# Merging 16-row inverses to 32 with block diagonal weights, in a delta-rule attention kernel on eight cores

### What does this kernel compute?

```python
xn = layernorm(x)                                   # x: (4, 512, 256)
q, k, v = split(silu(causal_conv4(xn @ qkv_w.T)))   # 16 q heads, 4 k and v heads, 128 wide
q, k = l2norm(q) / sqrt(128), l2norm(k)
a, b = exp(log_sigmoid(xn @ gk_w.T) / 16), sigmoid(xn @ b_w.T)
for t in range(512):                                # a scan over the tokens, per head
    S = S * a[t]
    S = S + outer(k[t], (v[t] - k[t] @ S) * b[t])
    o[t] = q[t] @ S
s = (rmsnorm(o) * out_norm_w * silu(xn @ g_w.T)) @ o_w.T
f1, f2 = xn @ ternary(w1).T, xn @ ternary(w2).T
out = x + s * silu((sigmoid(f1) * f2) @ ternary(w3).T)
```

### What was edited?

The merge from 16 to 32 is laid out anew. The 16x16 inverses are turned on ScalarE in the elimination's layout (stage Bt) and stored to two zeroed images in HBM, as 32-wide blocks (`first_d`) and as block diagonals of 64 (`second_d`); each image is then loaded whole (T0, WD). GpSimd spreads the off-diagonal blocks into block diagonal weights (stage Wb). The first product takes 16 matmuls of 128x64 weights per group in place of 64 of 16x16, the second 32 matmuls of 32x64 weights in place of 64 of 16x32. The result comes out transposed: VectorE adds it to the turned blocks over the whole tile and transposes once, where it transposed before the first product, added, and transposed again. The zeroing of DA, X16 and D1 goes; at the start a constant tile is loaded and the two images are zeroed by DMA. All five orders and the PSUM homes are new; the lists of TensorE hold no fillers now, and ScalarE's begins `XT0.0 P0.0 Fsum0.0` in place of `Fsum0.0 XT0.0 Fsum1.0 P0.0` (Fsum: sums of the absolute FFN weights; XT: copy of the transposed input; P: projections).

```diff
     pe="""
-        XT0.0 XT1.0 P0.0 W0.0 P1.0 Fsum0.0 Fsum1.0 P2.0 P3.0 Zlin.0 GR.0 TK.0 P4.0 G0.0 P5.0 Zsum.0 Zrow.0 G1.0 P0.1
...
+        XT0.0 XT1.0 P0.0 Fsum0.0 P1.0 TK.0 GR.0 Fsum1.0 P2.0 P3.0 Zlin.0 P4.0 G0.0 G1.0 Zsum.0 P5.0 Zrow.0 Fsum2.0
...
-                def store_inverses(n, p, _):
+                def store_turned(n, p, _):
+                    wait(sp, C["bt"], n, 1)
+                    wait(sp, C["t0l"], n - 1, 1)
+                    if n == 0:
+                        sp.wait_ge(s_image, 32)
+                    for b in range(4):
+                        dst = first_d.rearrange("(b r) (u t) -> b u r t", b=4, t=32)[b][:, 0:16, 0:16]
+                        sp.dma_start(dst, blkT[32 * b:32 * b + 32:2]).then_inc(C["tst"].sem(n), 16)
+
+                def store_second(n, p, _):
                     wait(sp, C["sub"], n, 2 * STEPS)
-                    wait(sp, C["da"], n - 1, 4)
-                    wait(sp, C["d1"], n - 1, 4)
-                    sp.dma_start(tri_d, blkU[p]).then_inc(C["tuw"].sem(n), 16)
-
-                def place_inverses(n, p, _):
-                    wait(sp, C["tuw"], n, 1)
-                    wait(sp, C["dr"], n - 1, 1)
-                    wait(sp, C["dl"], n - 1, 1)
+                    wait(sp, C["wdl"], n - 1, 2)
                     if n == 0:
-                        sp.wait_ge(s_init, INIT)
+                        sp.wait_ge(s_image, 32)
                     for b in range(4):
-                        src = tri_d.rearrange("(b u) r t -> b r u t", b=4)[b]
-                        sp.dma_start(DA[32 * b:32 * b + 16, :].rearrange("p (u t) -> p u t", t=16), src).then_inc(C["da"].sem(n), 16)
-                    for b in range(4):
-                        src = tri_d.rearrange("(b u a) r t -> a b r u t", a=2, b=4)[1, b]
-                        sp.dma_start(D1[32 * b + 16:32 * b + 32, :].rearrange("p (u t) -> p u t", t=16), src).then_inc(C["d1"].sem(n), 16)
+                        lo = 32 * (b % 2) + 16
+                        dst = second_d.rearrange("(b r) (u t) -> b u r t", b=4, t=64)[b][:, :, lo:lo + 16]
+                        sp.dma_start(dst, blkU[p][32 * b + 1:32 * b + 32:2]).then_inc(C["dst"].sem(n), 16)
+
+                def load_turned(n, p, _):
+                    wait(sp, C["tst"], n, 4)
+                    wait(sp, C["m16"], n - 1, 1)
+                    wait(sp, C["tt"], n - 1, 1)
+                    sp.dma_start(T0[:, :], first_d).then_inc(C["t0l"].sem(n), 16)
+
+                def load_second(n, p, _):
+                    wait(sp, C["dst"], n, 4)
+                    wait(sp, C["z16"], n - 1, 2)
+                    for h in range(2):
+                        sp.dma_start(WD[64 * h:64 * h + 64, :], second_d[:, CW * h:CW * h + CW]).then_inc(C["wdl"].sem(n), 16)
...
+                def spread_blocks(n, p, j):
+                    wait(pool, C["bp"], n, NC)
+                    wait(pool, C["m16"], n - 1, 1)
+                    if n == 0:
+                        pool.wait_ge(s_xi, 16)
+                    dst = W16[:, CW * j:CW * j + CW].rearrange("p (u b t) -> p u b t", u=8, b=4)
+                    src = BP[p][:, 2 * CW * j:2 * CW * (j + 1)].rearrange("p (u b t) -> p u b t", u=8, b=4)[:, :, :, 16:32]
+                    own = XI[:, 256:260].unsqueeze(1).unsqueeze(3).to_broadcast([P, 8, 4, 16])
+                    pool.tensor_tensor(dst, src, own, ALU.mult).then_inc(C["wb"].sem(n), 1)
...
-                def quarter(j):
-                    return range(UNITS // 4 * j, UNITS // 4 * (j + 1))
...
-                def first_product(n, p, j):
-                    wait(pe, C["ta"], n, 1)
-                    if j == 0:
-                        wait_bank(pe, "Sb", 0, n)
-                    for u in quarter(j):
-                        for b in range(4):
-                            k = slice(32 * b, 32 * b + 16)
-                            mm = pe.matmul(bank("Sb", 0, n)[k, 16 * u:16 * u + 16], unit(BP[p][k], u, P, 32 * b + 16, 32 * b + 32),
-                                           unit(TA[k], u, 32, 0, 16), start=True, stop=True)
+                def first_product(n, p, _):
+                    wait(pe, C["t0l"], n, 1)
+                    wait(pe, C["wb"], n, 2)
+                    wait_bank(pe, "Sb", 0, n)
+                    for u in range(UNITS):
+                        h, v = u // 8, u % 8
+                        mm = pe.matmul(bank("Sb", 0, n)[64 * h:64 * h + 64, 16 * v:16 * v + 16], unit(W16, u, 64, 0, 64),
+                                       unit(T0, u, 32, 0, 16), start=True, stop=True)
                     mm.then_inc(C["m16"].sem(n), 1)
 
                 def second_product(n, p, j):
-                    wait(pe, C["da"], n, 4)
+                    wait(pe, C["wdl"], n, 2)
                     wait(pe, C["x16"], n, 1)
                     if j == 0:
                         wait_bank(pe, "Sc", 0, n)
-                    z, d = bank("Sc", 0, n)[:, 0:CW // 2].rearrange("p (u t) -> p u t", u=UNITS), DA[:, :].rearrange("p (u t) -> p u t", u=UNITS)
-                    for u in quarter(j):
-                        for b in range(4):
-                            k = slice(32 * b, 32 * b + 16)
-                            mm = pe.matmul(z[32 * b:32 * b + 32, u], unit(X16[k], u, 32, 0, 32), d[k, u, 16:32], start=True, stop=True)
+                    wait(pe, C["z16"], n, j)
+                    for u in half(j):
+                        h, v = u // 8, u % 8
+                        for q in range(2):
+                            k = slice(64 * h + 32 * q, 64 * h + 32 * q + 32)
+                            mm = pe.matmul(bank("Sc", 0, n)[64 * q:64 * q + 64, 32 * u:32 * u + 32], unit(WD[k], v, 64, 0, 64),
+                                           unit(XI[k], v, 32, 0, 32), start=True, stop=True)
...
+                def turn_blocks(n, p, _):
+                    wait(act, C["sub"], n, 2 * STEPS)
+                    wait(act, C["tst"], n - 1, 4)
+                    act.copy(blkT, blkU[p].rearrange("p r t -> p t r")).then_inc(C["bt"].sem(n), 1)
...
-                def turn_blocks(n, p, _):
-                    wait(dve, C["da"], n, 4)
-                    wait(dve, C["m16"], n - 1, 4)
-                    dve.transpose(TA[:, :], DA[:, :]).then_inc(C["ta"].sem(n), 1)
-
-                def right_half(n, p, _):
-                    wait(dve, C["z16"], n, 4)
-                    wait(dve, C["d1"], n, 4)
+                def add_turned(n, p, _):
+                    wait(dve, C["z16"], n, 2)
+                    wait(dve, C["t0l"], n, 1)
+                    wait(dve, C["x32"], n - 1, 2)
+                    wait(dve, C["tc"], n - 1, 2)
+                    dve.tensor_tensor(TD[:, :], T0[:, :], bank("Sc", 0, n)[:, :], ALU.add).then_inc(C["tt"].sem(n), 1)
+
+                def lt(n, p, _):
+                    wait(dve, C["tt"], n, 1)
                     wait(dve, C["z32"], n - 1, 2)
                     wait(dve, C["ur"], n - 1, 4)
-                    d, r, z = (t.rearrange("p (u t) -> p u t", u=UNITS) for t in (DB[:, :], D1[:, :], bank("Sc", 0, n)[:, 0:CW // 2]))
-                    dve.tensor_tensor(d[:, :, 16:32], r, z, ALU.add).then_inc(C["dr"].sem(n), 1)
-
-                def lt(n, p, _):
-                    wait(dve, C["dr"], n, 1)
-                    wait(dve, C["dl"], n, 1)
-                    wait(dve, C["x32"], n - 1, 2)
-                    wait(dve, C["tc"], n - 1, 2)
-                    dve.transpose(TD[:, :], DB[:, :]).then_inc(C["tt"].sem(n), 1)
+                    dve.transpose(DB[:, :], TD[:, :]).then_inc(C["db"].sem(n), 1)
```

More of the change, by code:

```diff
@@ L47 @@
 C_EYE = C_END
-C_DRAM = C_EYE + 256
+C_XI = C_EYE + 256
+C_MASK = C_XI + 256
+C_DRAM = C_MASK + 4
 STEPS = 15
@@ L80 @@
[L80 to L84, removed]
@@ L98 @@
-    dve="""
[L99 to L116, removed]
@@ new lines @@
+        XT0.0 XT1.0 P0.0 Fsum0.0 P1.0 TK.0 GR.0 Fsum1.0 P2.0 P3.0 Zlin.0 P4.0 G0.0 G1.0 Zsum.0 P5.0 Zrow.0 Fsum2.0
+        P0.1 G0.1 TV.0 G1.1 E0.0 E1.0 E2.0 E3.0 Fu0.0 P1.1 P2.1 TK.1 E0.1 QK0.0 P3.1 P4.1 GR.1 E1.1 E2.1 E3.1 Fu1.0
+        G0.2 P5.1 Fu2.0 Fu3.0 Fu4.0 P0.2 SQ0.0 E0.2 Fu5.0 P1.2 Fd0.0 TV.1 E1.2 Fd1.0 P2.2 QK1.0 P3.2 SQ1.0 Sb0.0 P4.2
+        Sc0.0 TK.2 Sy1.0 E2.2 QK0.1 Lc0.0 Lx1.0 P5.2 GR.2 Ld0.0 Ly1.0 P0.3 Le0.0 P1.3 QK1.1 E3.2 Lf0.0 Sb0.1 Rp0.0
+        Sc0.1 E0.3 Rd0.0 SQ0.1 Sy1.1 Ra1.0 TK.3 QK0.2 Lc0.1 Rp1.0 TV.2 Lx1.1 GR.3 E1.3 Rd1.0 Ld0.1 Ly1.1 E2.3 E3.3
@@ new lines @@
+        Ra2.0 Le0.1 G1.2 P2.3 Lf0.1 SQ1.1 Rq2.0 Rb2.0 Rp0.1 P3.3 Rc2.0 Rd2.0 Rd0.1 P4.3 Ra3.0 Ra1.1 Rq3.0 Rb3.0 Rp1.1
+        SQ0.2 Rc3.0 Sb0.2 Rd1.1 Sc0.2 QK1.2 Sy1.2 G0.3 Lc0.2 Ra2.1 Lx1.2 TV.3 P5.3 Rb2.1 Ld0.2 Ly1.2 Rq2.1 Rd2.1 Rc2.1
+        Le0.2 Rq3.1 Ra3.1 OT0.0 Lf0.2 Sb0.3 Rp0.2 Rb3.1 Sc0.3 Rd0.2 Sy1.3 Ra1.2 OT1.0 Lc0.3 Lx1.3 Rp1.2 Rc3.1 Ld0.3
+        Ly1.3 Rd1.2 OUT0.0 Le0.3 Ra2.2 Rq2.2 Lf0.3 SQ1.2 Rb2.2 Rp0.3 OT0.1 Rd2.2 Rd0.3 Rc2.2 Ra3.2 Ra1.3 OUT1.0 Rp1.3
```

(71 more changed lines are left out.)

50 lines of the change are left out of this document (16 added, 34 removed).

### What did one profiled run look like?

The page is one execution under the profiler, slowest core; times in us unless marked ns, Lnnn a source line. Parts: engine busy times, 40 slices in busy tenths (PEclk is TensorE's granted clock), DMA queues, the critical chain, the costliest instruction groups (busy, mean ns, idle before and its releaser), DMA issues.

```text
span 223.5 us, 6707 instructions; the slowest of 8 cores (216.8 to 223.5 us)
## 1 busy us (share of the span) xinstructions
PE 202.9 (91%) x2640; PEld 142.7 (64%) x2640; DVE 155.6 (70%) x443; ACT 137.9 (62%) x301; POOL 39.3 (18%) x65
## 2 busy tenths in 40 slices
...
GB/s 117 241 294 258 81 0 56 229 81 73 54 127 96 6 73 129 106 61 181 28 3 63 52 22 0 6 73 36 4 3 49 5 0 3 94 0 94 3 95 47
DMA packets 45451, 16.43 MB, mean 74 GB/s; under 512 B 39724, under 2 KB 42732, under 8 KB 45420
## 3 DMA queue, kind: packets, MB, share of 16 engines
...
## 4 chain that ended last, share of the span: by engine, by line
PE 55%; ACT 11%; DMA 11%; DVE 9%; SPq 7%; issue 5%; POOL 1%; DVEq 0%; ACTq 0%
PE bank L541 8%; PE bank L613 6%; PE bank L721 5%; PE bank L747 5%; DMA DA<-tri_d 5%; PE bank L708 4%; DMA raws<-in_w1t 3%; PE bank L596 3%; PE bank L730 3%; SPq L427 3%; PE bank L739 2%; PE bank L552 2%; PE bank L653 2%; PE bank L640 2%; ACT L859 2%
## 5 line engine op out<-in xcount | busy, mean ns | idle before, releaser
L1047 DVE SCALAR_TENSOR_TENSOR cacc<-bank,cwt,cacc 128x256 f32<-128x256 f32 (+3 forms) x56 | 32.7, 591 | 10.9 <-ACT cacc L841 10.3
L541 PE MATMUL bank<-xnT,wt 128*128 128x259 f32 (+1 forms) x96 | 33.4, 475 | 3.9 <-ACT xnT L1027 3.9
L471 POOL TENSOR_TENSOR cacc<-cacc,last_tap 128x256 f32<-128x256 f32 x16 | 11.6, 726 | 81.8 <-DVE cacc L1047 81.8
L541 PEld LDWEIGHTS bank<-xnT,wt 128*128 128x128 f32 x96 | 17.6, 195 | 13.0 <-issue 11.6
L552 PE MATMUL bank<-wg,xnT 128*128 128x512 f32 x32 | 15.5, 601 | 0.8 <-issue 0.8
L494 POOL TENSOR_TENSOR fo<-fx,nhalf 128x8 f32<-128x8 f32 x4 | 6.6, 1642 | 53.3 <-DVE fx L1163 53.3
L841 ACT ACTIVATE cacc<-bank,cwt 128x256 f32<-128x256 f32 (+1 forms) x24 | 13.1, 545 | 3.2 <-PE bank L541 2.9
L613 PE MATMUL bank<-wot,outs 128*128 128x256 f32 x64 | 14.8, 379 | 0.0
L613 PEld LDWEIGHTS bank<-wot,outs 128*128 128x128 f32 x64 | 11.8, 190 | 1.8 <-issue 0.5
L1171 DVE SCALAR_TENSOR_TENSOR outs<-outs,fo,SG 128x128 f32<-128x128 f32 x32 | 8.8, 346 | 3.2 <-POOL fo L494 2.9
L973 ACT ACTIVATE sq<-outs 128x128 f32<-128x128 f32 x32 | 9.5, 301 | 2.1 <-DVE outs L1156 2.1
...
## 6 DMA issues: line engine op xcount, KB each, us to landing
...
```

Of the source, the lines that this page charges most:

```text
L471: pool.tensor_tensor(a, a, last_tap[t % 2][:, :], ALU.add).then_inc(C["tapped"].sem(n), 1)
L541: mm = pe.matmul(bank("P", t, n)[:, 0:SEQ - lo], wt[:, t, kk, :], xnT[:, kk, lo:SEQ], start=(kk == 0), stop=(kk == KD - 1))
L1047: dve.scalar_tensor_tensor(a, b, cwt[:, n, t, 3 - d:4 - d], a, ALU.mult, ALU.add).then_inc(C["conv"].sem(n), 1)
```

### How fast was the old version?

| what | value |
|---|---|
| median of 3 runs | 223.7 us (223.37 to 225.29) |
| the profiled execution: time, span of its slowest core | 225.25 us, 223.5 us |
| spans of the eight cores | 216.8 to 223.5 us |
| TensorE matmuls, busy | 202.9 us (91%), 2640 instructions |
| VectorE, busy | 155.6 us (70%), 443 instructions |
| ScalarE, busy | 137.9 us (62%), 301 instructions |
| GpSimd, busy | 39.3 us (18%), 65 instructions |
| DMA packets | 45451, of which 39724 under 512 B |

### What did the forecast say?

TensorE was taken to bound most of the span, busy for 91% of it. The terms summed as 223.7 - 5.5 - 1.5 - 2.5 = 214.2 us, with a range of 209 to 220.5 us.

### Faster or slower?

The kernel now needs 4.2% more time.

The kernel became slower. Its median is 234.4 us (five executions, 233.6 to 239.0) beside 224.65 us of the kernel before (five, 223.4 to 228.3); the ratio is 1.042, with a 95% interval of 1.035 to 1.049. The prediction was 214.2 us.

A forecast was written before the change was run, and what follows sets the result against it.

The forecast's parts named there:

- the product term: Merge on TensorE: 80 of 128 products per group go, 48 new ones at 19 ns each; 5.5 of 7.5 us gained.
- The start: At the start, ScalarE copies the transposed input first, so projections begin about 3 us sooner; 2.5 us counted.
- The fillers: TensorE's filler products, 4.0 us, lie half in idle time; taking them out gains 1.5 us.
- The rival that was named: TensorE idles ahead of late merges, clock drops three times more, stores delay groups: 227 us; slower by over 1%: 0.05.

### Why was the prediction wrong?

The prediction was 214.2 us, from three gains: 5.5 us by fewer products, 1.5 us by taking out the fillers (products on zeros that nothing reads), 2.5 us at the start. Two steps failed above all: the product term had the wrong sign, and the sum had no term for TensorE's clock. The kernel took 234.4 us.

**The main cause is the granted clock of TensorE.** In the new orders the narrow products of the merge (to 32 and then to 64) stand close together, with little wide work and no fillers among them. Behind a wait as short as 0.8 us the clock falls to its lower level, and it stays there: for 13.6 us from 76 to 78 us on in four of the eight cores, for 20.5 us in the slowest core from 158 us on, while TensorE is busy without a gap. The mean core spent 21.6 us at the low level in place of 9.5, and lost 7.9 us to the clock while its span grew by 7.2 us. With wide products of about the same TensorE time in place of the new ones, and orders, semaphores and transfers unchanged, no low stretch was longer than 3.4 us and the kernel took 222.7 us; the same wait of 0.8 to 1.1 us at the first merge, behind which the clock fell on five cores, was followed by no fall on any. So it is the narrow products, and not the waits alone. With 24 filler products put among the narrow ones the clock cost 6.2 us per core, in place of 13.9. With the old merge in the new orders it was 14.3 us, beside 6.0 us in the kernel before: it comes with the new orders, which hold no fillers, for either kind of narrow product. How it divides between the orders and the missing fillers is open; with ten filler products put back ahead of the merges it was 9.7 us. The Trainium skill, page "TensorE: Matmul & The Clock Gate", section "Part 1: The HAM clock gate", states that the slow clock is the default and activity releases it; the traces agree, and add that a TensorE that is 100% busy can remain at 0.50.

**The products did not get cheaper, and that term had the wrong sign.** The step was that 48 products at 19 ns each would take 0.9 us per group in place of 2.8 us. Two faults are in it. The row of the merge to 64, the nearest one in the trace of the kernel before, counts instructions, two for a product, so its 4.8 us are for 128 products, 37 ns each. And the new shapes cost more than that one. At full clock the first step's 16 products of 128x64 weights took 1.83 us, 114 ns each, and the second step's 32 took 2.24 us, 70 ns each: 4.1 us per group. The old 128 took 1.27 and 1.32 us in the group from 71.5 us on, some 20 ns each, 2.6 us in all, with the four blocks of a unit at four different places of the array. So each group costs TensorE 1.5 us more, where 1.9 us less were forecast. "Part 3: Packing small matmuls — row/col tiling" of the same page of the Trainium skill states that tiles at different positions run concurrently. That fits, and no run here isolates it: 48 products that fill more of the array took longer than 128 that share it. The section "LDWEIGHTS (loading the stationary operand)" of that page of the Trainium skill puts a load at its columns divided by 1.2, in ns, which makes an estimate of 53 ns for 64 columns; the first step's 32 instructions came 57 ns apart. The second step's 64, whose weights have 64 columns too but 32 rows, came 35 ns apart, so by that estimate alone its price does not come out. Over the kernel, old and new merge in the same orders differ by 3.3 us at full clock, to the new one's disadvantage: 209.4 and 212.7 us.

**The start came as forecast, and was given back.** The copy of the input went first and the projections began 3.2 us sooner in the mean of the eight cores (12.1 us after, 15.3 before). The exponents, which wait for a load from HBM, then began when they had before (39.5 and 39.4 us): from the issue of the load to the first exponent 4.3 to 5.1 us passed on the first five cores, instead of 2.1 to 3.6 us on four of them before. Two weight loads of 512 KB were issued next to it; that they slowed it is likely and not shown. I had priced only a full ScalarE behind the start, not the transfers.

**The fillers.** Of 4.0 us I counted 1.5 as a gain. With ten filler products put back ahead of the merges the kernel took 2.0 us more at full clock and 4.2 us less for the clock, and the time was the same (233.7 us beside 234.0). So the size of the term was about right as work, and what it left out, the clock, ate it up. The old merge in the new orders, with no fillers, took 209.4 us at full clock, 4.0 us less than the kernel before: as much as the terms for start and fillers together, though where these 4.0 us are gained is open, as the lead of the start ends at the exponents.

**The rival that was named had the right quantity, the clock, and the wrong way to it.** It had TensorE idle more ahead of the late merges, and the clock fall more often, by three stretches that cost 2.8 us each, for 227 us. What happened is that on the slowest core the wait ahead of the first product shrank (3.8 us, 5.7 before) and the clock did not fall more often (22 stretches on eight cores from 24 us on, 23 before) but stayed down: 7.8 us on average in place of 3.3. That its 227 us came nearest to the 234.4 measured is in part luck. I gave it too little weight, because a busy TensorE looked to me like a safe one.

Together, for the mean core: at full clock no gain that is clear of error (0.7 us), where 9.5 us were forecast, and 7.9 us lost to the clock. Left open: how much of the clock's cost the new merge would bring in orders that were made for it with more wide work among its stages. The trial of the new merge in the old orders (256.1 us) does not tell, as TensorE there waited 14.9 us for images that came late.
